# Ten blocks of softmax rows through TensorE instead of eighteen, the rest through the transposing DMA

## The chip, the cores and the metric

The kernel runs on all 8 cores of one Trainium2 chip, with the same program on each. Every core takes half of one of the 4 sequences (2048 tokens of 4096), so no core waits for another. The metric is the device time in microseconds of the slowest core; the kernel before has a median of 521.34 us over 3 runs (520.84 to 522.25).

## The reference

One transformer layer with post-norm, input x of 4 x 4096 x 1024 in float32:

```
q = x @ Wq + bq   (16 heads of 64)      k, v = x @ Wk + bk, x @ Wv + bv   (2 key/value heads of 64)
scores = q . k over a window of 256 positions around each query     (no scaling)
out    = softmax(scores) @ v                                        -> 1024 columns
x = layernorm(x + out @ Wo + bo)
r = sigmoid(xr @ W_r^T), k = relu(xk @ W_k^T)^2, with xr, xk = mu * x + (1 - mu) * x_previous_token
x = layernorm(x + r * (k @ W_v^T))
```

## The kernel before, in words

**Tiling.** A core works through 33 query blocks of 64 tokens. A block sees 320 key positions and has 4 steps j = 0 to 3; one step is one score tile for each of the two key/value heads (4 query heads of each, laid out so that 128 rows are 2 heads x 64 tokens). Steps are numbered n = 4b + j, so there are 132 of them, and 172 slots in all, since the feed-forward part runs on behind.

**One step.** TensorE makes the scores (`qk`, L231, and the masks, L237) in one of two pairs of PSUM banks; VectorE takes the maximum (L529); ScalarE takes exp and the sums (L383) and writes the rows P to `p16`; VectorE multiplies them by the reciprocal sums (`normalise`, L534 and L541) once for two steps, a *pair*, and signals `s_nm`. For P @ V the rows have to be transposed into `pt`: a pair is 2 key/value heads x 5 tiles of 128 x 128.

**The two ways to transpose.** For blocks below `BT` TensorE does it: the units T (first head) and t (second head) are 5 transposes each into a bank of `pm` (L255); ScalarE copies T to `pt` (L397), VectorE copies t (L553). Block b has its units at the slots 4b + 2 (T), 4b + 3 (t), 4b + 4 (T) and 4b + 5 (t). From `BT` on SyncE issues one transposing DMA from `p16` to `pt` for each pair, at its slots 4b + 1 and 4b + 3 (`p_transpose`, L739), behind the wait for `s_nm`.

**Order of the work.** Five streams, one for each engine, run through the same slots; each is strictly in order. In slot n TensorE issues `qk(n + 1)`, then the slot's units, then `av(b)` (P @ V, L344) if n = 4b + 7. `plan_units` is the list of units: projections K, V, q of the five groups of 512 tokens (L270, L276), W (transposes of V, L262), o (the output projection, L289, at slots 8 tau + 9 and + 10), T/t, and from slot 62 on the feed-forward units k (L301), r (L309), v (L319), 12 in every 13 slots, of eight half-tiles h. All units take the three banks of `pm` in turn: unit u waits until unit u - 3 has been copied out.

VectorE in slot n: the maximum of step n + 1, `normalise` in slots 4b + 1 and 4b + 3, the token mix of half-tile h (`shift_diff` L591 and L595, `mix` L602 and L604, eight slots from 52 + 13h), then the copies of the slot's units (L553, L557, L565). ScalarE in slot n: exp of step n + 1, the output of attention (`ao_out`, L441), layer-norm pieces (L464, L469), then its units.

**Queues.** GpSimd issues all loads (float32 in memory, bf16 in the chip): it walks the slots too, three loads in four slots up to slot 59 (L627 inputs, L708, L714 `w16kf`, L716, L722 `w16r`, L724 `w16vf`), with layer-norm arithmetic and the residual loads (L698) between. SyncE issues, in the order of the slots, the transposing DMAs of P, those of the layer's rows y into `yT` (L747: y(0) and y(1) at slot 48, y(2) at 50, y(3) at 61, y(4) at 63, later two in every 13 slots), and the stores of the output (L767). `shift_diff(0)`, VectorE's slot 52, waits for y(0), y(1) and y(2) to have landed; `y_transpose` for y(2) itself waits on SyncE until y(1) has landed, and `shift_diff(1)`, slot 65, needs y(3) and y(4):

```
def y_transpose(tau, par, col, before):
    e.wait_ge(s_y, tau + 1)
    if before >= 1:
        e.wait_ge(d_yT[par], 16 * before)
```

`av(b)` waits for `pt`: for the copies of the T/t units of pair 1 below `BT`, for the two DMAs from `BT` on. `exp_step` of block b + 2 waits until block b's rows have been read from `p16`.

Of the kernel before, what the change touches and what calls it, by code (L numbers as in the profile page):

```python
# [27 lines left out]
QLO = (128, 0, 0, 0, 0)  # L28
QHI = (512, 512, 512, 512, 192)
GSLOT = (None, 8, 24, 36, 48)  # L30
BT = 18


def plan_units():
# [17 lines left out]
    for n in range(NSLOT):  # L52
# [7 lines left out]
        b, i = divmod(n - 2, 4)  # L60
        if 0 <= b < BT and n > 2:
            if n == 3:
# [47 lines left out]
def build_nc():  # L110
# [107 lines left out]
    def value_group(b):  # L218
        return min((b // 2 + 2 + b % 2) // 4, 4)

    def tensor(e):
# [103 lines left out]
        def av(b):  # L325

            r, k = b % 2, b // 2
            if b < BT:
                e.wait_ge(s_ea, ACT_COUNT[INDEX[("T", b, 1)]])
                e.wait_ge(s_ed, DVE_COUNT[INDEX[("t", b, 1)]])  # L330
            else:
                e.wait_ge(d_pt[r][0], 16 * ((b - BT) // 2 + 1))
                e.wait_ge(d_pt[r][1], 16 * ((b - BT) // 2 + 1))
            e.wait_ge(s_ed, DVE_COUNT[INDEX[("W", value_group(b), 1)]])
# [36 lines left out]
    def scalar(e):  # L371
# [3 lines left out]
        def exp_step(n):  # L375
            b, j = divmod(n, 4)
            e.wait_ge(s_mx, n + 1)
            if 2 <= b < BT + 2 and j % 2 == 0:
                e.wait_ge(s_mm, INDEX[("t", b - 2, j // 2)] + 1)
            if b >= BT + 2 and j % 2 == 0:  # L380
                e.wait_ge(d_pt[b % 2][j // 2], 16 * ((b - BT) // 2))
# [499 lines left out]
```

## Time and profile before

| | |
|---|---|
| median of 3 runs | 521.34 us |
| the profiled execution | 521.47 us, its span 519.9 us (slowest core, core 3) |
| spans of the 8 cores | 516.7 to 519.9 us |
| mean granted TensorE clock, core 3 | 0.953 |
| TensorE matmul / VectorE / ScalarE busy | 445.9 / 317.5 / 333.9 us |
| DMA | 48.25 MB; GpSimd's queue 27.7% and SyncE's 23.0% of the 16 engines' span |

The span runs from the first to the last instruction of the core; the time of the execution is 1.6 us longer. PE is TensorE's matmuls, PEld its weight loads, DVE VectorE, ACT ScalarE, POOL GpSimd, SP SyncE, SPq SyncE's DMA queue. A granted clock of 1.00 is 2.4 GHz, 0.50 is 1.2 GHz. In this execution slot 42, the first that the change touches, begins at about 149 us, slot 52 at 178, slot 62 at 207, slot 74 at 250 us.

### The profile page before, as it was taken

The numbers are of one execution on the slowest core, as the hardware profiler recorded it, in microseconds if no ns is written. First come the engines' busy times: TensorE is split into PE (matmuls) and PEld (weight loads), VectorE is DVE, ScalarE is ACT, GpSimd is POOL, SyncE is SP. The second block draws the span as 40 slices with busy tenths as digits, with TensorE's granted clock in tenths as the row PEclk, the third lists the DMA queues.
The fourth block names the chain that finished last, engine by engine and source line by source line (L and its number), as shares of the span: only waits on it lengthen the run. The fifth ranks groups of instructions, "written<-read, shape, count | busy, mean of one in ns | idle before, by whom it ended". The sixth has DMA issues, their size and how long they took to land.

```text
span 519.9 us, 10503 instructions; the slowest of 8 cores (516.7 to 519.9 us)
## 1 busy us (share of the span) xinstructions
PE 445.9 (86%) x3052; PEld 221.5 (43%) x3052; DVE 317.5 (61%) x793; ACT 333.9 (64%) x847; POOL 113.0 (22%) x298
## 2 busy tenths in 40 slices
PE   0778999999899877999969699978979789999990
PEld 0333444444445444544533353352435335454640
DVE  0046775565655787579775949873966795555421
ACT  0266869686868776766693669395749658536543
POOL 3222124030403231010130312040213022330303
PEclk9996999999999979899998989997989999999996
DMA  7999439956536483101573644383667438203112
GB/s 95 165 161 191 62 46 61 205 74 110 93 41 105 76 125 63 42 2 40 83 160 58 116 99 113 71 160 105 90 74 153 92 37 228 47 1 101 42 41 81
DMA packets 71448, 48.25 MB, mean 93 GB/s; under 512 B 59104, under 2 KB 60256, under 8 KB 71392
## 3 DMA queue, kind: packets, MB, share of 16 engines
q0 software_dynamic: 11632, 24.88, 27.7%
q1 hardware_dynamic: 59760, 22.70, 23.0%
q8 instruction: 26, 0.43, 0.4%
q14 instruction: 30, 0.25, 0.2%
HBM read 40.85 MB, written 8.39 MB: 95 GB/s over the span
## 4 chain that ended last, share of the span: by engine, by line
PE 62%; ACT 12%; DVE 9%; issue 8%; DMA 5%; POOL 1%; ACTq 0%; SPq 0%; DVEq 0%; POOLq 0%
PE pm L289 13%; PE pm L276 9%; PE pm L309 8%; PE pm L319 8%; PE pm L301 7%; ACT p L383 5%; PE po L344 5%; PE psc L231 4%; DVE nmax L529 4%; PE pm L255 3%; PE pm L291 2%; DMA bufq<-wq 2%; DMA bufx<-xt 2%; PE pm L270 2%; DVE p L541 2%
## 5 line engine op out<-in xcount | busy, mean ns | idle before, releaser
L383 ACT ACTIVATE p<-psc,nmax 128x320 bf16<-128x320 f32 x264 | 138.1, 535 | 93.0 <-DVE nmax L529 92.2
L529 DVE TENSOR_REDUCE nmax<-psc 128x2 f32<-128x640 f32 x132 | 108.1, 821 | 90.8 <-PE psc L237 90.3
L289 PE MATMUL pm<-w16o,ao 128*128 128x512 bf16 x272 | 68.3, 396 | 19.4 <-ACT ao L441 17.7
L541 DVE TENSOR_SCALAR p<-p,rall 128x320 bf16<-128x320 bf16 x264 | 62.6, 300 | 7.7 <-DVE rall L534 0.7
L276 PE MATMUL pm<-bufx,bufq 128*128 128x512 bf16 (+2 forms) x320 | 65.2, 349 | 1.7 <-DMA bufq<-wq 1.7
L301 PE MATMUL pm<-bufx,w16kf 128*128 128x256 bf16 x512 | 64.1, 282 | 0.6 <-ACT vt L429 0.6
L309 PE MATMUL pm<-w16r,bufx 128*128 128x512 bf16 x256 | 61.4, 388 | 1.5 <-ACT vt L429 0.9
L319 PE MATMUL pm<-w16vf,bufq 128*128 128x512 bf16 x256 | 59.7, 380 | 0.1
L383 ACT ACTIVATION_READ_ACCUMULATOR p<-psc,nmax 128x1 f32 x264 | 55.6, 210 | 0.0
L301 PEld LDWEIGHTS pm<-bufx,w16kf 128*128 128x128 bf16 x512 | 49.7, 101 | 12.4 <-issue 5.5
L231 PE MATMUL psc<-k,qy 64*128 64x320 bf16 x264 | 41.7, 313 | 10.3 <-ACT p L383 10.1
L289 PEld LDWEIGHTS pm<-w16o,ao 128*128 128x128 bf16 x272 | 25.2, 100 | 52.5 <-issue 28.2
L565 DVE SCALAR_TENSOR_TENSOR zx<-pm,zx 128x512 f32<-128x512 f32 x34 | 23.5, 690 | 37.9 <-PE pm L291 37.9
L676 POOL TENSOR_TENSOR st<-st 128x1 f32<-128x1 f32 x17 | 5.6, 327 | 179.5 <-ACT junk L464 179.5
L276 PEld LDWEIGHTS pm<-bufx,bufq 128*128 128x128 bf16 x320 | 28.4, 100 | 30.7 <-issue 10.6
L571 DVE SCALAR_TENSOR_TENSOR zb<-bufq,pm 128x512 f32<-128x512 f32 x32 | 21.8, 684 | 29.5 <-PE pm L319 24.6
L255 PE MATMUL pm<-ident_s,p 128*128 128x128 bf16 x360 | 33.4, 226 | 7.5 <-ACT qy L421 5.6
L309 PEld LDWEIGHTS pm<-w16r,bufx 128*128 128x128 bf16 x256 | 23.7, 99 | 32.0 <-issue 8.8
L344 PE MATMUL po<-pt,v 128*64 128x256 bf16 (+1 forms) x396 | 37.2, 292 | 0.0
L319 PEld LDWEIGHTS pm<-w16vf,bufq 128*128 128x128 bf16 x256 | 23.1, 97 | 28.8 <-issue 3.7
L255 PEld LDWEIGHTS pm<-ident_s,p 128*128 128x128 bf16 x360 | 23.6, 101 | 22.5 <-issue 18.1
L433 ACT ACTIVATE bufq<-pm 128x512 f32<-128x512 f32 x32 | 19.0, 602 | 21.3 <-PE pm L309 21.3
(80 smaller groups left out, 568.1 us busy)
## 6 DMA issues: line engine op xcount, KB each, us to landing
zx<-xres POOLq DMA_DIRECT2D x17, 512.0 KB, 5.6
out<-zb SPq DMA_DIRECT2D x16, 512.0 KB, 3.1
bufx<-xt POOLq DMA_DIRECT2D x16, 256.0 KB, 8.5
bufq<-wq POOLq DMA_DIRECT2D x4, 512.0 KB, 11.3
w16o<-wo POOLq DMA_DIRECT2D x8, 256.0 KB, 11.3
w16kf<-wkf POOLq DMA_DIRECT2D x8, 256.0 KB, 9.2
w16r<-wr POOLq DMA_DIRECT2D x8, 256.0 KB, 6.8
w16vf<-wvf POOLq DMA_DIRECT2D x8, 256.0 KB, 8.2
```

Source lines behind the costliest of these rows:

```text
L231: e.matmul(psc[:, 2 * (n % 2) + g, 0:320], qb[64 * g:64 * g + 64, b + 1, 2 * j:2 * j + 2, :], k16[64 * g:64 * g + 64, 64 * b:64 * b + 320] ...
L255: mm = e.transpose(pm16[:, bank, 128 * c:128 * c + 128], src[:, 128 * c:128 * c + 128], eye)
L276: mm = e.matmul(pm[:, bank, 0:QHI[a] - QLO[a]], wq[b // 2][:, kc, 128 * (b % 2):128 * (b % 2) + 128], xt[:, a % 2, kc, QLO[a]:QHI[a]], sta ...
L289: e.matmul(pm[:, bank, :], ao[:, a % 2, kc, :], w16o[:, kc, 512 * b:512 * b + 512], start=(kc == 0), stop=False)
L301: mm = e.matmul(pm[:, bank, 256 * j:256 * j + 256], w16kf[:, kc, 128 * dc:128 * dc + 128], xk[a % 2][:, kc, :], start=(kc == 0), stop=(kc ...
L309: mm = e.matmul(pm[:, bank, :], xr[(a // 2) % 2][:, kc, 128 * (a % 2):128 * (a % 2) + 128], w16r[:, kc, 512 * b:512 * b + 512], start=(kc ...
L319: mm = e.matmul(pm[:, bank, :], kact[(a // 2) % 2][:, kc, 128 * (a % 2):128 * (a % 2) + 128], w16vf[:, kc, 512 * b:512 * b + 512], start=( ...
L344: mm = e.matmul(po[64 * g:64 * g + 64, :].rearrange("p (s k q) -> p k s q", k=2, q=128)[:, kind, :, :], v16[lo:hi, (b + kind) % 2, vc, 64 ...
L383: a = e.activation(p16[:, b % 2, j // 2, g, j % 2, :], psc[:, 2 * (n % 2) + g, 0:320], AF.Exp, bias=nmax[:, n % 4, g:g + 1], accum_out=sal ...
L529: e.tensor_reduce(nmax[:, n % 4, :], psc[:, 2 * (n % 2):2 * (n % 2) + 2, 0:320], mybir.AxisListType.X, ALU.max, negate=True).then_inc(s_mx, 1)
L541: t = e.tensor_scalar(part, part, rall[:, b % 2, r:r + 1], None, ALU.mult)
L565: e.scalar_tensor_tensor(z, src, 1.0, z, ALU.mult, ALU.add, accum_out=st1[:, a % 2, b:b + 1]).then_inc(s_ed, 1)
```

## The change

One constant. The units T and t exist for the blocks 0 to 9 instead of 0 to 17; the blocks 10 to 17 go by SyncE's transposing DMA, as 18 to 32 do before. Every wait that depends on `BT` follows it. Nothing else is edited; since the units are counted through, the bank of `pm` that each later unit takes shifts.

```
@@ -28,7 +28,7 @@
 QLO = (128, 0, 0, 0, 0)
 QHI = (512, 512, 512, 512, 192)
 GSLOT = (None, 8, 24, 36, 48)
-BT = 18
+BT = 10
```

## Rows read from the trace of the kernel before

**Rows 1.** The page: busy time by engine, and the chain by engine

```profile
PE 445.9 (86%) x3052; PEld 221.5 (43%) x3052; DVE 317.5 (61%) x793; ACT 333.9 (64%) x847; POOL 113.0 (22%) x298
PE 62%; ACT 12%; DVE 9%; issue 8%; DMA 5%; POOL 1%; ACTq 0%; SPq 0%; DVEq 0%; POOLq 0%
```

**Rows 2.** Windows by stage: window, its length, busy by engine, clock, DMA share, GB/s

```profile
151.00:178.00 27.00, 26.22 (x207) 12.98 (x207) 16.66 (x46) 19.85 (x54) 5.50 (x14) 1.00 0.46 79
178.00:207.00 29.00, 21.42 (x200) 13.08 (x196) 24.27 (x65) 20.72 (x60) 8.64 (x21) 0.88 0.60 92
207.00:252.50 45.50, 42.94 (x310) 22.00 (x312) 33.46 (x82) 30.51 (x82) 5.28 (x15) 0.96 0.15 37
294.40:339.00 44.60, 40.51 (x267) 19.47 (x264) 32.97 (x82) 29.22 (x79) 7.23 (x22) 0.96 0.44 104
```

**Rows 3.** Timeline of TensorE: a T unit and what follows; L301 at both clocks

```profile
159.49 0.44 PE L255 MATMUL pm<-ident_s,p 128*128 128x128 bf16 x5
159.86 0.31 PE L231 MATMUL psc<-k,qy 64*128 64x320 bf16 x2
...
207.59 3.11 PE L301 MATMUL pm<-bufx,w16kf 128*128 128x256 bf16 x16
...
215.02 1.91 PE L301 MATMUL pm<-bufx,w16kf 128*128 128x256 bf16 x16
```

**Rows 4.** The tile pt: ns min/median/max, first and last start; its DMAs' landing

```profile
L553 DVE COPY pt<-pm x36: 476/486/493, 39.3 to 248.8; 128x640 bf16<-128x640 bf16 x36
L739 SPq DMA_TRANSPOSE pt<-p x30: 1320/1340/2137, 248.4 to 444.1; - x30
...
DMA to landing us min/median/max: 3.3/3.6/6.0
```

**Rows 5.** Timeline of VectorE, slots 47 and 52 to 57

```profile
164.06 0.94 DVE L541 TENSOR_SCALAR p<-p,rall 128x320 bf16<-128x320 bf16 x4
...
178.66 0.81 DVE L529 TENSOR_REDUCE nmax<-psc 128x2 f32<-128x640 f32 x1
179.39 0.18 DVE L591 COPY yT<-yT 128x8 bf16<-128x8 bf16 x1
...
182.83 0.94 DVE L541 TENSOR_SCALAR p<-p,rall 128x320 bf16<-128x320 bf16 x4
183.69 0.48 DVE L602 SCALAR_TENSOR_TENSOR bufx<-bufx,cols_s,yT 128x256 bf16<-128x256 bf16 x1
...
184.48 0.48 DVE L553 COPY pt<-pm 128x640 bf16<-128x640 bf16 x1
...
192.53 0.82 DVE L529 TENSOR_REDUCE nmax<-psc 128x2 f32<-128x640 f32 x1
193.27 0.17 DVE L534 RECIPROCAL rall<-sall 128x4 f32<-128x4 f32 x1
...
207.34 0.81 DVE L529 TENSOR_REDUCE nmax<-psc 128x2 f32<-128x640 f32 x1
```

**Rows 6.** Landing of y's DMA, issued at 80.6, 89.6, 111.0, 182.9, 250.0 us

```profile
DMA to landing us min/median/max: 13.4/13.4/13.4
DMA to landing us min/median/max: 15.3/15.3/15.3
DMA to landing us min/median/max: 9.3/9.3/9.3
DMA to landing us min/median/max: 7.9/7.9/7.9
DMA to landing us min/median/max: 3.1/3.1/3.1
```

**Rows 7.** The same windows' view over the burst of loads in slots 46 to 50

```profile
160.00:174.00 14.00, 13.22 (x101) 6.54 (x98) 8.02 (x20) 10.11 (x29) 2.63 (x5) 1.00 0.88 150
```

**Rows 8.** Timeline of TensorE: o units that wait for ScalarE's copy of attention's output

```profile
218.10 1.89 PE L289 MATMUL pm<-w16o,ao 128*128 128x512 bf16 x8 [0.88 <-ACT ao L441]
271.68 2.35 PE L289 MATMUL pm<-w16o,ao 128*128 128x512 bf16 x8 [3.27 <-ACT ao L441]
```

## What the change was predicted to do

> **What bounds the kernel now.** I read the page first: TensorE's matmuls are busy 445.9 of 519.9 us, 86% of the span, and the chain of waits that ended last runs 62% through TensorE, with ScalarE at 12% and VectorE at 9% [rows 1]. So TensorE is the bound, but not everywhere. Then the windows by stage, cut where the work changes, for the slots that the change touches (42 to 73) and for a later stretch that already works as all of them would [rows 2]:
> - Stage A, slots 42 to 51, q projections with a T or t unit each: TensorE 26.22 of 27.00 us. It is the bound.
> - Stage B, slots 52 to 61, small projections beside the first token mix: TensorE only 21.42 of 29.00, VectorE 24.27. VectorE is nearly full, TensorE starves and falls to a mean clock of 0.88.
> - Stage C, slots 62 to 74, the first feed-forward half-tile: TensorE 42.94 of 45.50. The bound again.
> In the same rows the DMA engines are busy 0.46, 0.60 and 0.15 of the time. "Thinly spread" holds for C; in A and B the loads come in bursts, 0.88 over the 14 us from 160 to 174 us [rows 7].
>
> **What goes from TensorE.** 8 blocks x 2 pairs x 2 heads are 32 units of 5 transposes, 160 in all. One unit takes from 159.49 to 159.86 us, 0.37 us of TensorE's stream (its busy time of 0.44 overlaps the next instruction) [rows 3]: 10 units in A are 3.7 us, 10 in B another 3.7, 12 in C are 4.4. With them go 16 copies on ScalarE and 16 on VectorE of 486 ns [rows 4], 0.40 us each in VectorE's stream (from 184.48 to the next maximum at 184.88, a pitch that I take over for all of them). In A and C these lie beside TensorE's work and pay nothing themselves; in B, VectorE's five (2.0 us) are on the path.
>
> **What comes.** 16 transposing DMAs on SyncE, 1.34 us of its queue each and 3.3 to 6.0 us from issue to landing where they are used today, median 3.6 [rows 4]. `av(b)` comes in slot 4b + 7 and pair 1 is issued at VectorE's slot 4b + 3, which leaves about four slots, 8.5 us at A's and B's new pace (27 us for 10 slots, less 3.7, is 2.3 a slot, less the time of `normalise`). At 3.6 us that is hidden; it would not be at more than 8.5. The price under load stands in no row for P itself, so I bound it: below by 3.3, above by the y transposes issued while loads were in flight. Those landed after 13.4, 15.3, 9.3 and 7.9 us, against 3.1 for one with the DMA engines to itself, though a y carries only 8 tiles where P has 10 [rows 6].
>
> **The queue that they are moved past.** SyncE is in order. Today nothing stands before y(0), y(1), y(2), so they go out as early as 80.6, 89.6 and 111.0 us [rows 6] and `shift_diff(0)` finds them landed at 179.39 us. With the change y(0) and y(1) stand behind block 11's pair 1 and y(2) behind block 12's pair 0, and y(2) also waits on SyncE for y(1) to land. Step by step: the scaling of block 11's pair 1 ends at 164.06 + 0.86 = 164.9 us [rows 5]; five T/t units lie ahead of that point, so it moves to 163.05. SyncE then issues P (1.34), y(0) (1.3), and y(1) at 165.7 us. That is in the middle of the burst, which begins a little earlier too, and behind two transposes in the same queue, so the loaded rows apply: 9.3 to 15.3 us [rows 6], landing between 175.0 and 181.0; I take 12.3, the middle, 178.0. Then y(2) is issued and lands 3.1 to 7.9 us later [rows 6]; I take 4.5, since most of the burst is over: 182.5, with ends at 178.1 and 188.9. VectorE wants it at 179.39 - 3.7 = 175.7. So VectorE stands for 2.4 to 13.2 us, taken as 6.8, rounded to 7.0. Behind it in VectorE's order stands every later maximum, so ScalarE's exp, then TensorE's `qk(56)`, wait with it. P of block 12 pair 1 is held on SyncE by the same wait, and lands near 184; its `av` is at slot 55, later than that.
>
> **A rule weighed.** What the rows show: the same transpose takes 3.1 us alone and 9.3 to 15.3 beside loads [rows 6]. The Trainium skill ("DMA: Bandwidth & Descriptors", "Rules for kernel authors") says that a transpose next to ordinary DMAs needs nothing, and that spreading transfers over issuing engines gains no bandwidth because all of them share the same 16 DMA engines and interleave. The second half is the trace's behaviour; the first, read as advice on timing, would leave the stall out and give the sum of the first rival. The skill ("VectorE: DVE Perf Modes", "The three transpose paths") also prices a 128 x 128 bf16 transpose at 1309 ns by DMA and 390 ns by TensorE: an estimate from it is 13.1 us for a pair's ten tiles, which would put a wait before every `av`. The trace disagrees on both numbers (3.6 us for ten, 0.37 for five), so the sum goes by the trace.
>
> **The sum.** A: -3.7 us. B, from the maximum at 178.66 to the one at 207.34, takes 28.7 us [rows 5]. VectorE's own work there without the t copies: 10 maxima at 0.74 (192.53 to 193.27) = 7.4; 5 `normalise` at 1.13 (0.27 for the reciprocal, 0.86 from 182.83 to 183.69) = 5.6; 8 slots of mix at 0.80 (183.69 to 184.48) = 6.4; `shift_diff` from 179.39 to 181.02 = 1.6; two sums of o at about 0.7 = 1.4: together 22.4. I add 1.0 for the two slots at the end where ScalarE holds TensorE, and the 7.0: 30.4, so B costs +1.7. C: -4.4, and two things take part of it back: the o units wait for ScalarE's copy (0.88 us today [rows 8]) and a T unit stood in the slot between, so two such waits grow by up to 0.4 each, +0.8; and `shift_diff(1)` waits for y(4), which now goes behind block 15's pair 1. Today 6.0 us lie between `normalise` and that point, and two slots there lose 0.37 each, so 6.0 us of P's issue and y's landing become visible for about +0.8. Last, +1.0 for `av` of blocks 11 and 13, whose DMAs run beside the loads of A and B (0 by the 3.6 us, 5 each by the 13.4). Sum: -3.7 + 1.7 - 4.4 + 0.8 + 0.8 + 1.0 = -3.8 us. Behind slot 74 the code is the same and the gain is carried to the end. The profiled execution took 521.47 us, 0.13 over the median of the runs, so against the median: 521.34 - 3.8 = 517.5 us.
>
> On the clock: after a starved stretch TensorE works at 1.2 GHz for a while. The first k unit takes 3.11 us where a later one takes 1.91 [rows 3], 1.2 us that are already paid before. I expect it paid again, and once more inside B, where TensorE has slack.
>
> **Rivals.**
> 1. *No stall.* y(1) and y(2) land in time, because the burst moves or the queues share well. For it: y at 182.9 took only 7.9 us [rows 6]. Against it: the two issues are in series and need 165.7 + 3.1 + 3.1 = 171.9 at the very best, 175.7 is the limit, and the burst fills the DMA engines to 0.88 [rows 7]. Time: A -3.7, B 23.4 - 28.7 = -5.3, C -2.8: 521.34 - 11.8 = 509.5 us.
> 2. *Slower: the load-time transposes decide.* If y(1) takes the upper price, 15.3, and y(2) 7.9, the stall is 13.2 instead of 7.0 (+6.2), and block 13's P, issued in B where loads fill the DMA engines to 0.60 already [rows 2], takes 13.4, 5 us more than the 8.5 of cover (+4 beyond the 1.0). Sum -3.8 + 10.2 = +6.4: 527.7 us. It decides from a stall of about 11 us on. For it: three of the four loaded rows are 9.3 or more with a single transpose in the queue, and here there are three or four. Against it: the loads at hand at 165 us are fewer than at 80.
> 3. *Given back elsewhere.* The stretch that already works by DMA, slots 88 to 100, has the same mix of units as C and takes 44.6 us against C's 45.5 [rows 2], only 0.9 less, not 4.4; there the o units wait for ScalarE up to 3.27 us and the next ones run at the low clock [rows 8]. If C gains 0.9 and not 2.8, the sum is -1.9: 519.4; with a stall of 8.5 instead of 7, 520.9, no change. Against it: that stretch carries ScalarE's second layer norm, which C hardly has.
>
> **How the numbers follow.** A measurement here tells about 0.3% (1.6 us) from no change. Forecast 0.45, with its own range 513.5 to 521.5; rival 1 0.17; rival 2 0.26; rival 3 0.12. Faster: 0.34 of the forecast, 0.17 and 0.04 = 0.55. Same: 0.10, 0.07 and 0.01 of rival 2 = 0.18. Slower: the rest, 0.27. The range that leaves a tenth out on each side reaches most of the way to both ends: 510.5 to 526.5.
>
> **What would show it.** L255 x200 instead of x360; slots 42 to 51 shorter by 0.37 us each. A wait of L591 on the DMA into `yT` of about 7 us near 176 us, with y(1) landing about 12 us after its issue; TensorE's clock at 0.5 behind it; no such wait means rival 1. Slots 62 to 74 in about 42.7 us, with waits of L289 on L441 of 1.3 us. Waits of L344 on the DMA into `pt` of 5 us would mean rival 2. The prediction is wrong if y(1) lands before 171 us, if TensorE's slots in A do not shorten, or if a wait appears behind slot 74 that is not there today.

## The result, and the profile after

The changed kernel is slower, by 1.6%: a median of 530.16 us over 4 runs (526.07 to 532.63). Its ratio to the kernel before is 1.0155, with a 95% interval of 1.0115 to 1.0196. The forecast was 517.5 us, the range ended at 526.5. Now and then an execution of any version runs with one die or both at a lower clock and takes some per cent longer; these are left out of every time and ratio below.

First the page of the changed kernel (core 3, the slowest again): span, busy time by engine, the slices of TensorE, of the granted clock and of the DMA engines, the two DMA queues, the chain by engine.

```profile
span 529.3 us, 10103 instructions; the slowest of 8 cores (516.5 to 529.3 us)
PE 441.1 (83%) x2892; PEld 214.0 (40%) x2892; DVE 310.4 (59%) x777; ACT 324.0 (61%) x831; POOL 111.0 (21%) x298
PE   0778999999899357789888899987979888999990
PEclk9997999999799668699998979998989898999997
DMA  7998527381939979755563455375537439103011
q1 hardware_dynamic: 80752, 27.94, 29.6%
q0 software_dynamic: 11632, 24.88, 27.5%
PE 53%; ACT 11%; DMA 11%; DVE 11%; issue 8%; SPq 4%; POOL 1%; ACTq 0%; DVEq 0%; POOLq 0%
```

TensorE has 160 matmuls less than in [rows 1] and is 4.8 us less busy, yet the span is 9.4 us longer. The DMA's share of the chain went from 5% to 11%, and SyncE's queue, absent before, holds 4%. The hole stands in slices 14 to 16 (one slice is 13.2 us, so 172 to 212 us): TensorE at 3, 5 and 7 tenths, its clock at 6, 6 and 8, the DMA engines at 9, 7 and 9.

The windows by stage, as in [rows 2], with cuts at this kernel's own stage limits (up to the first late `av`, up to the first k unit, and the first feed-forward half-tile):

```profile
149.00:172.60 23.60, 23.49 (x150) 9.85 (x148) 12.62 (x35) 17.49 (x51) 5.56 (x14) 1.00 0.64 93
172.60:217.70 45.10, 22.87 (x167) 12.47 (x165) 23.66 (x62) 18.25 (x57) 7.33 (x21) 0.70 1.00 131
217.70:260.40 42.70, 39.29 (x252) 18.59 (x248) 31.24 (x78) 27.03 (x77) 5.01 (x15) 0.96 0.66 95
```

In the middle window TensorE works 22.87 of 45.10 us at a mean clock of 0.70 while the DMA engines are busy all the time (1.00). Who waits for what there is in the timelines of TensorE and VectorE:

```profile
172.62 0.34 PE L262 MATMUL pm<-ident_s,vt 128*128 128x128 bf16 x3
181.81 1.77 PE L344 MATMUL po<-pt,v 64*64 64x256 bf16 x12 [8.85 <-DMA pt<-p]
...
184.00 1.46 PE L276 MATMUL pm<-bufx,bufq 128*128 128x192 bf16 x8
...
187.51 0.83 PE L276 MATMUL pm<-bufx,bufq 128*128 128x192 bf16 x8
...
212.94 1.77 PE L344 MATMUL po<-pt,v 64*64 64x256 bf16 x12 [4.11 <-DMA pt<-p]
...
217.50 0.45 PE L231 MATMUL psc<-k,qy 64*128 64x320 bf16 x2 [1.93 <-ACT p L383]
217.99 3.48 PE L301 MATMUL pm<-bufx,w16kf 128*128 128x256 bf16 x16
```

```profile
161.75 0.82 DVE L529 TENSOR_REDUCE nmax<-psc 128x2 f32<-128x640 f32 x1 [1.30 <-PE psc L237]
...
184.18 0.82 DVE L529 TENSOR_REDUCE nmax<-psc 128x2 f32<-128x640 f32 x1 [8.85 <-PE psc L237]
190.15 0.19 DVE L591 COPY yT<-yT 128x8 bf16<-128x8 bf16 x1 [5.15 <-DMA yT<-qy]
...
218.60 0.81 DVE L529 TENSOR_REDUCE nmax<-psc 128x2 f32<-128x640 f32 x1
```

Three waits on the DMA: `av` of block 11 for 8.85 us, the token mix for y for 5.15, `av` of block 13 for 4.11. All eight cores have these three: 4.2 to 11.1 us for block 11, 2.5 to 6.1 for y, 2.3 to 6.0 for block 13. The lines at 161.75, 184.18 and 218.60 are the same instructions as those at 163.05 (the first of slot 47, 1.01 us before the L541 shown), 178.66 and 207.34 in the kernel before [rows 5].

Where P was late is seen in SyncE's queue. Its timeline:

```profile
163.84 10.31 SPq L739 DMA_TRANSPOSE pt<-p  x1
174.24 6.13 SPq L747 DMA_TRANSPOSE yT<-qy  x1
```

And by the view of the tile `pt`, for block 11's two transposes, issued at 159.6 and 163.8 us, how long the issue held the queue (min, median, max in ns) and how long they took to land:

```profile
L739 SPq DMA_TRANSPOSE pt<-p x2: 1732/6019/10306, 159.6 to 163.8; - x2
DMA to landing us min/median/max: 17.6/18.3/18.9
```

The two land after 18.9 and 17.6 us, where [rows 4] has 3.3 to 6.0. The second also holds SyncE for 10.31 us instead of 1.34, so that y(0) is issued only at 174.2, and y(0) holds it for 6.13 more. From there the y transposes land after 8.2, 3.3 and 6.1 us: y is late because it is issued late. The loads beside them, by the view of the DMA queues from 160 to 176 us (median us to landing at the end of a line):

```profile
q0 software_dynamic: 963, 2.02, 83.2%
q1 hardware_dynamic: 1508, 0.38, 22.4%
...
zx<-xres POOLq DMA_DIRECT2D x1, 512.0 KB, 12.6
w16r<-wr POOLq DMA_DIRECT2D x2, 256.0 KB, 12.5
w16vf<-wvf POOLq DMA_DIRECT2D x2, 256.0 KB, 12.8
pt<-p SPq DMA_TRANSPOSE x2, 18.3
```

GpSimd's queue (q0) has 83.2% of the engines' time and 2.02 MB, SyncE's (q1) 22.4% and 0.38 MB; a single pair of P is 0.33 MB. The disturbance also differs from core to core: core 4 waits 7.2 us in all for `pt` and spans 516.5 us, no longer than before; cores 5 and 7 wait 14.0 and 14.5 us and span 528.2 and 527.5. The wait does not order them all: core 6 waits 7.7 us and spans 525.3; what else parts them stands below, behind slot 74.

### The profile page after: what moved, and what is told of

It reads as the page before. It is cut to its first block, busy times and chain, and to the rows that moved or that the text cites. A ratio compares the mean times of both kernels' runs of the same rounds, so it can differ in the third digit from the quotient of the medians.

```text
span 529.3 us, 10103 instructions; the slowest of 8 cores (516.5 to 529.3 us)
## 1 busy us (share of the span) xinstructions
PE 441.1 (83%) x2892; PEld 214.0 (40%) x2892; DVE 310.4 (59%) x777; ACT 324.0 (61%) x831; POOL 111.0 (21%) x298
## 4 chain that ended last, share of the span: by engine, by line
PE 53%; ACT 11%; DMA 11%; DVE 11%; issue 8%; SPq 4%; POOL 1%; ACTq 0%; DVEq 0%; POOLq 0%
PE pm L289 11%; PE pm L276 8%; PE pm L309 8%; PE pm L319 7%; DMA yT<-qy 5%; PE pm L301 5%; PE po L344 4%; ACT p L383 4%; DVE nmax L529 4%; PE psc L231 3%; DMA bufq<-wq 3%; DMA pt<-p 3%; SPq L739 2%; DVE p L541 2%; PE pm L255 2%
## 5 line engine op out<-in xcount | busy, mean ns | idle before, releaser
L289 PE MATMUL pm<-w16o,ao 128*128 128x512 bf16 x272 | 71.1, 409 | 19.8 <-ACT ao L441 19.6
L276 PE MATMUL pm<-bufx,bufq 128*128 128x512 bf16 (+2 forms) x320 | 68.3, 363 | 0.8 <-DMA bufq<-wq 0.8
L541 DVE TENSOR_SCALAR p<-p,rall 128x320 bf16<-128x320 bf16 x264 | 62.5, 300 | 7.5 <-DVE rall L534 0.5
L301 PE MATMUL pm<-bufx,w16kf 128*128 128x256 bf16 x512 | 63.7, 281 | 0.6 <-ACT vt L429 0.6
L231 PE MATMUL psc<-k,qy 64*128 64x320 bf16 x264 | 42.4, 319 | 17.7 <-ACT p L383 17.5
L301 PEld LDWEIGHTS pm<-bufx,w16kf 128*128 128x128 bf16 x512 | 49.4, 101 | 13.1 <-issue 6.4
L344 PE MATMUL po<-pt,v 128*64 128x256 bf16 (+1 forms) x396 | 39.1, 304 | 13.0 <-DMA pt<-p 13.0
L276 PEld LDWEIGHTS pm<-bufx,bufq 128*128 128x128 bf16 x320 | 29.9, 104 | 31.4 <-issue 11.6
L344 PEld LDWEIGHTS po<-pt,v 128*64 128x64 bf16 (+1 forms) x396 | 20.2, 113 | 34.5 <-issue 30.0
L231 PEld LDWEIGHTS psc<-k,qy 64*128 64x128 bf16 x264 | 13.2, 94 | 48.8 <-issue 42.9
L433 ACT ACTIVATE bufq<-pm 128x512 f32<-128x512 f32 x32 | 18.9, 600 | 20.3 <-PE pm L309 20.3
## 6 DMA issues: line engine op xcount, KB each, us to landing
w16o<-wo POOLq DMA_DIRECT2D x8, 256.0 KB, 11.7
```

Of the source, the lines that this page charges most:

```text
L231: e.matmul(psc[:, 2 * (n % 2) + g, 0:320], qb[64 * g:64 * g + 64, b + 1, 2 * j:2 * j + 2, :], k16[64 * g:64 * g + 64, 64 * b:64 * b + 320] ...
L276: mm = e.matmul(pm[:, bank, 0:QHI[a] - QLO[a]], wq[b // 2][:, kc, 128 * (b % 2):128 * (b % 2) + 128], xt[:, a % 2, kc, QLO[a]:QHI[a]], sta ...
L289: e.matmul(pm[:, bank, :], ao[:, a % 2, kc, :], w16o[:, kc, 512 * b:512 * b + 512], start=(kc == 0), stop=False)
L301: mm = e.matmul(pm[:, bank, 256 * j:256 * j + 256], w16kf[:, kc, 128 * dc:128 * dc + 128], xk[a % 2][:, kc, :], start=(kc == 0), stop=(kc ...
L344: mm = e.matmul(po[64 * g:64 * g + 64, :].rearrange("p (s k q) -> p k s q", k=2, q=128)[:, kind, :, :], v16[lo:hi, (b + kind) % 2, vc, 64 ...
L541: t = e.tensor_scalar(part, part, rall[:, b % 2, r:r + 1], None, ALU.mult)
```

## Experiments

Times are medians, and each ratio is to the kernel before run beside it, with its 95% interval. The kernel before had a median of 521.3 us beside the change, 521.5 beside e1 to e3, 523.4 beside e5 to e8 and 521.8 beside e9 to e12, so kernels of different groups are compared by their ratios and not by their medians.

| kernel | us | ratio | interval |
|---|---|---|---|
| the change | 530.16 | 1.0155 | 1.0115 to 1.0196 |
| e1, no weight loads in the stretch | 514.58 | 0.9867 | 0.9833 to 0.9900 |
| e2, y early | 523.54 | 1.0052 | 1.0030 to 1.0074 |
| e3, 15 blocks by TensorE | 518.60 | 0.9943 | 0.9917 to 0.9968 |
| e5, e2 with small pieces | 523.65 | 1.0018 | 0.9995 to 1.0042 |
| e6, 12 blocks, y early, loads early | 516.93 | 0.9879 | 0.9851 to 0.9907 |
| e7, the same with 10 blocks | 519.63 | 0.9933 | 0.9906 to 0.9961 |
| e8, before without weight loads | 522.35 | 0.9975 | 0.9959 to 0.9991 |
| e9, 12 blocks, y early, old loads | 519.27 | 0.9946 | 0.9925 to 0.9966 |
| e10, 12 blocks, y behind, loads early | 516.10 | 0.9885 | 0.9860 to 0.9910 |
| e11, 18 blocks, loads early | 522.31 | 1.0008 | 0.9989 to 1.0026 |
| e12, e6 again | 515.83 | 0.9874 | 0.9822 to 0.9926 |

**e1: take the loads away.**

```
             if 16 <= piece < 19:                                   (GpSimd; pieces 23 to 27 likewise)
-                e.dma_start(w16r[:, piece - 16, :], wr_in.ap()[piece - 16]).then_inc(d_wr, 16)
+                pass
...
             if 28 <= piece < 36:
-                e.dma_start(w16vf[:, piece - 28, :], wvf_in.ap()[piece - 28]).then_inc(d_wvf, 16)
+                pass
```

On TensorE the waits for `d_wr` and `d_wvf` go, and the r and v units read `w16kf`. The kernel leaves W_r and W_v out, so its result is not that of the layer.

> The changed kernel without the 16 loads of w16r and w16vf (the r and v units read w16kf instead, so W_r and W_v are left out of the result). Theory L (the transposes are late because loads are in flight): the waits of av on the DMAs of P (8.9 and 4.1 us), the 5.2 us of the token mix on y and SyncE's blocked 10.3 us go, only the residual loads disturb; 10 to 12 us below the kernel before, 510 to 513 us. Rival Q (SyncE's own queue holds too many transposes there, 1.3 us of issue and 3.3 to 4.6 us of landing each, in series with the y transposes): the waits stay within 2 us of what they are, time 526 to 531 us.

Measured 514.58 us, ratio 0.9867: 1.3% below the kernel before and 2.9% below the changed one. In the profile no core has a wait of `av` on `pt` at all, and the token mix finds y landed on all eight although y(0) to y(2) still stand behind P. The landing of P on core 3:

```profile
DMA to landing us min/median/max: 3.3/3.6/5.8
```

The longest landing of P over the cores is 5.7 to 8.9 us. Rival Q is out: SyncE's queue held the same instructions in the same order and nothing waited for `pt`. The gain is 7 us where 10 to 12 were expected: core 3 spans 508.9 us, 11.0 less than in the kernel before, but core 1 is the slowest here, with 514.9. So it is shown that P and y were late because the loads were in flight. The sum of what their absence should give is not met on core 1. One part is TensorE's clock: behind the same wait of 1.63 us core 1's o unit at 401.65 takes 2.60 us at a lower clock, core 3's 1.89, and again at 429.20; two such stretches cost 3.2 us in the changed kernel (below, behind slot 74). The rest is not traced.

**e8: the control for e1**, the same edit to the kernel before.

> The kernel before (18 blocks by TensorE) without the loads of w16r and w16vf, the r and v units reading w16kf (W_r and W_v left out). A control: if loads cost time only by delaying transposes, the time stays at 520.5 to 522 us. Rival: loads slow the engines or the granted clock for themselves, and this is 3 us or more faster.

Measured 0.9975 (0.9959 to 0.9991), about 1.3 us. So of e1's 7 us some 1.3 belong to the loads as such, and about 5.6, the difference of the two ratios, to the change when nothing disturbs it.

**e2: undo the reordering on SyncE.**

```
 for n in range(NSLOT):                       (SyncE)
+            if n == 38:
+                y_transpose(0, 1, 128, 0); y_transpose(1, 0, 0, 0); y_transpose(2, 0, 128, 1)
```

(and y(0) to y(2) left out of their old slots)

> The changed kernel with y(0), y(1), y(2) issued at SyncE's slot 38, before any transpose of P stands in the queue. The prediction's own step (the y transposes moved behind P cost the time): the token mix finds y landed, 5.2 us come back, and P of block 12 is no longer held up; av of block 11 waits as before, since its two DMAs were issued ahead of y: 522 to 526 us. Rival (the waits overlap, so that what y no longer costs the transposes of P do): under 2 us, 528 to 530 us.

Measured 523.54 us, ratio 1.0052: 6.6 us less than the changed kernel by the medians, 1.0% (5.4 us) by the ratios, as its theory said. Core 3 still waits for P: `av` of block 11

```profile
179.22 1.76 PE L344 MATMUL po<-pt,v 64*64 64x256 bf16 x12 [7.87 <-DMA pt<-p]
```

and its longest landing is 19.7 us. So the y order, the step that the prediction put first, cost time, about as much as it was priced at; it was not the larger one. Without it the change is still slower than before.

**e3: move only the blocks that have the DMA engines to themselves.** `BT = 15`.

> TensorE transposes for blocks 0 to 14, the DMA from block 15, whose first DMA is issued at slot 61, after the last weight load. Theory L: no wait on P or y beyond 1 us, 12 units of 0.37 us leave stage C, of which 2.4 us were kept in the changed kernel: 518 to 519.5 us, 2 to 3.4 us below the kernel before. Rival Q: the same, since no y stands between them. Rival G (given back behind stage C, where the changed kernel lost 1.4 us): 520 to 522 us.

Measured 518.60 us, ratio 0.9943, some 3 us below the kernel before, as the theory had it. No core waits for `pt`; the landings of core 3 stand below. Twelve units at 0.37 us are 4.4 us, of which 3 arrive.

```profile
DMA to landing us min/median/max: 3.3/3.6/7.0
```

**e4: the disputed cost by itself.** A kernel with nothing but DMAs: for each load shape three transposes of 128 x 1280, each waited for, the first issued once the first of 12 loads has landed. In short form:

```
for k in range(5):                      # alone, 2 KB, 1 KB, 512 B, 4 KB
    if k: e.wait_ge(d_f[k], 16)         # SyncE; GpSimd issues the 12 x PARTS[k] loads of stage k
    for i in range(3):
        e.dma_start(dst[k][:, i, :, :], rows[:, :], transpose=True).then_inc(d_t[k][i], 16)
        e.wait_ge(d_t[k][i], 16)
```

> No part of the layer: per stage, three transposing DMAs of 128 x 1280, one after the other, on SyncE's queue; alone, then beside 12 loads of 128 x 1024 on GpSimd's queue written in pieces of 2 KB, 1 KB and 512 B, and unconverted in 4 KB. Theory P (an engine takes one packet of each queue in turn, 80 transposing packets to an engine, 0.19 us for a load packet of 2 KB): 3.3 us alone, 16 to 19 beside 2 KB, 9 to 11 beside 1 KB, 6 to 8 beside 512 B, 16 to 19 beside 4 KB. Rival F (the two queues share the engines' time in halves): 5 to 6.5 us beside all four. Rival S (the loads slow every access equally, whatever their pieces): the same long landing beside all four.

Landings on core 1, stage by stage. A load of the 2 KB stage reads float32 and writes bf16 in pieces of 2 KB; that of the 4 KB stage writes float32. In these two stages only the first transpose fell beside loads, in the other two more than one did:

```profile
L49 SPq DMA_TRANSPOSE alone<-rows x3: 1336/1347/1354, 3.7 to 10.7; - x3
DMA to landing us min/median/max: 3.3/3.4/3.5
L49 SPq DMA_TRANSPOSE load2k<-rows x3: 1339/1349/4880, 22.7 to 45.4; - x3
DMA to landing us min/median/max: 3.4/3.4/19.2
L49 SPq DMA_TRANSPOSE load1k<-rows x3: 1345/2757/2815, 55.5 to 80.8; - x3
DMA to landing us min/median/max: 3.4/9.7/15.5
L49 SPq DMA_TRANSPOSE load<-rows x3: 1477/1821/2939, 90.5 to 108.1; - x3
DMA to landing us min/median/max: 7.8/9.6/11.4
L49 SPq DMA_TRANSPOSE load4k<-rows x3: 1238/1326/4922, 129.3 to 151.9; - x3
DMA to landing us min/median/max: 3.3/3.3/19.1
```

The tile named `load` is that of the 512 B stage. A transpose that takes 3.4 us alone takes 19.2 beside 2 KB pieces (18.7 to 20.9 over the cores), 19.1 beside 4 KB (17.7 to 20.0), 15.5 and 9.7 beside 1 KB, and 7.8 to 11.4 beside 512 B (5.6 to 11.7). The first one of the 2 KB stage also held SyncE's queue for 4.88 us (3.8 to 6.8 over the cores), with no other transpose in flight. Over its whole time, 22.7 to 41.9 us, and then over two microseconds of it, 36 to 38, the two queues moved (packets, MB, share of the engines):

```profile
q0 software_dynamic: 1476, 2.67, 89.4%
q1 hardware_dynamic: 1312, 0.33, 11.8%
...
q0 software_dynamic: 192, 0.36, 96.4%
q1 hardware_dynamic: 192, 0.05, 17.9%
```

Two things make the 19.2 us. From 22.7 to 27 us not one packet of the transpose passes, while 277 of the loads do. Alone the gap is about 1 us; it is 4.5 us beside 1 KB (55.5 to 60), 4.2 beside 4 KB (129.3 to 133.5), 3.6 for the second transpose beside 512 B (98.4 to 102) and 1.5 for the first. After it the queues take turns packet by packet: 192 to 192 here, and on the other seven cores the two counts of these two microseconds lie within 5% of each other. A transpose moves 0.33 MB in 1312 packets of 256 B, so it gets few bytes beside one that moves 2 KB in each. That bears out theory P for the part behind the gap; the gap was in no theory, and no run shows what makes it.

What a turn costs is the time for which a load packet holds its engine. By the shares and counts while the first transpose was in flight, an estimate is 0.19 us at 2 KB, 0.18 at 4 KB, 0.12 at 1 KB and 0.07 at 512 B. That is why 4 KB pieces cost no more than 2 KB pieces.

Over whole transposes the counts of the smaller pieces are not equal: beside 512 B 1305, 2308 and 2677 load packets to 1312 for the three transposes, beside 1 KB 1976 for the first. The equal sum of the first of these is chance: from 94 to 96 us it is 182 to 943. For 512 B the turns are seen in e5 below. Rivals F (5 to 6.5 us everywhere) and S (the same everywhere) are out. P's own figure for 512 B, 6 to 8 us, was somewhat low. The Trainium skill ("DMA: Bandwidth & Descriptors", "Queues, rings and completion order") states the arbitration: each DMA engine goes round its queues packet by packet. The prediction did not weigh that sentence. By the counts behind the gap this trace agrees. The Trainium skill counts several descriptors to a packet in that section; whether the trace's packets are the same ones, no run here shows.

**e5: the same mechanism inside the kernel.** e2 with each load of `w16r` and `w16vf` issued as four.

```
+        def quarters(dst, src, c, s):
+            for p in range(4):
+                e.dma_start(dst[:, c, 256 * p:256 * p + 256],
+                            src.ap()[c, :, 256 * p:256 * p + 256]).then_inc(s, 16)
```

> As the changed kernel with y early, and each of the 16 loads of w16r and w16vf issued as four of a quarter of the columns, so that a packet carries 512 B instead of 2 KB; the same bytes. Theory P (one packet of each queue in turn): P's DMAs beside loads land after 7 to 12 us instead of 15 to 19, the waits of av shrink from 8 to under 3 us: 517 to 521 us. Rival S (what counts is the bytes that the loads move, not their pieces): waits as they are, 523 to 526 us. Rival G (GpSimd's issue time, 36 to 48 us more, pushes loads or layer norms late): over 526 us.

Measured ratio 1.0018 (0.9995 to 1.0042) against e2's 1.0052 (1.0030 to 1.0074). The intervals overlap, so a gain is possible but not shown. The longest landings of P are 13.4 to 15.1 us over the cores where e2 has 13.0 to 19.7, not the 7 to 12 expected, and the waits of `av` sum to 4.0 to 8.8 us against 5.5 to 10.1. The expectation failed by its size, and the trace shows in part why. Core 3 issues the two transposes of block 11's pair 1 and block 12's pair 0 at 163.0 and 167.5 us. From 164 to 170 us only 141 transposing packets pass against 1008 of the loads (the DMA queues' view shows 128 packets of 2 KB or more among them, from the residual load, which kept its large pieces). From 176 to 178 us:

```profile
q0 software_dynamic: 531, 0.24, 88.5%
q1 hardware_dynamic: 532, 0.13, 48.2%
```

The turns are there at 512 B too, on all eight cores within 5%. Small pieces shorten them, but no such gain is seen in the stretch before. In the changed kernel it is the same with 2 KB: from the issue of block 11's pair 0 at 159.6 to 163.8 us 199 load packets pass and no transposing one, and from 170 to 174 us 371 to 373. There a third stretch is added: from 176 to 180 us only 44 load packets pass and yet no more than 663 transposing ones, which hold the engines for 135% of the time. Turns with the loads do not explain that stretch, and it stays open; two transposes and a y are in the queue by then. Rival G (late loads) did not show.

**e6 and e7: move the loads instead.** One piece in every slot from 12 to 47, y early, `BT = 12` in e6, 10 in e7.

```
-            piece = 3 * ((n - 12) // 4) + (n - 12) % 4 if n >= 12 and (n - 12) % 4 < 3 else -1
+            order = [*range(9), 13, 14, 15, *range(9, 13), 16, 17, 18, *range(23, 28), *range(19, 23), *range(28, 36)]
+            piece = order[n - 12] if 12 <= n < 48 else -1
```

> DMA from block 12, y early, and the 36 load pieces at one in every slot from 12 to 47 instead of three in four up to slot 59, the weights ahead of the inputs where the order allows it. Theory L: from slot 49 on only residual loads are in flight, no wait on P over 1 us, 24 units of 0.37 us gone, of which 60 to 80% is kept: 514 to 517 us. Rival (the denser loads make the inputs late for TensorE before slot 48): 520 us and more, with waits on DMA into bufx.

> The same denser loads with the change's BT = 10. Theory L: blocks 10 and 11 still issue P beside the last weight loads, so a wait of 2 to 8 us at av of block 11 remains: 516 to 521 us, slower than the version with block 12. Rival (BT alone counts, more blocks by DMA are better once the second burst is gone): below the version with block 12, 512 to 514 us.

e6: 516.93 us, ratio 0.9879. No core waits for `pt`; on core 3 all 42 transposes land in 7.3 us or less:

```profile
L740 SPq DMA_TRANSPOSE pt<-p x42: 1239/1340/2657, 171.2 to 437.3; - x42
...
DMA to landing us min/median/max: 3.3/3.5/7.3
```

e7: 519.63 us, ratio 0.9933, slower than e6 by 0.5% (the intervals just touch), although it takes 8 more units from TensorE: the first blocks again meet weight loads, and `av` of block 11 waits on core 3:

```profile
177.44 1.77 PE L344 MATMUL po<-pt,v 64*64 64x256 bf16 x12 [4.89 <-DMA pt<-p]
```

Both as the theory has it; the rival that only the number of blocks counts is out.

**e9, e10, e11, e12: e6 with one of its three parts left out at a time, and e6 once more.** e9 keeps the old pace of the loads, e10 puts y(0) to y(2) back at slots 48 and 50, e11 is the kernel before with the new pace alone (so without y early as well), e12 is e6 again.

> DMA from block 12, y early, the loads at their old pace (three in four slots up to 59). It splits the last result: does the version with block 12 gain by leaving out the first burst (blocks 10 and 11) or by moving the loads? Theory L: P of block 13 and 14 is issued beside the second burst, av of block 13 waits 2 to 4 us, 24 units gone otherwise: 0.5 to 1% slower than the same kernel with early loads, 518 to 521 us. Rival (only the first burst counts): as fast as with early loads, 515 to 517 us.

> DMA from block 12 and early loads, but y(0) to y(2) at their old slots 48 and 50. Theory L: with no weight load in flight and one transpose of P before y(2), the token mix waits 0 to 2 us: within 0.4% of the kernel with y early, 516 to 519 us. Rival (the order on SyncE costs by itself, loads or not): 3 us or more of wait, 519 us and more.

> The kernel before (18 blocks by TensorE) with the denser loads alone. A control for the version with block 12. Theory L: TensorE still does all transposes, so the loads' place does not matter: within 0.3% of the kernel before. Rival: the denser loads bring a gain of their own (1% and more), and the blocks moved to the DMA less than thought.

> DMA from block 12, y early, denser loads once more, beside the three kernels that each lack one of these parts: 1.0 to 1.4% below the kernel before, and not slower than any of the three.

e9: 0.9946. Block 11 is TensorE's again, and the wait stands at block 13, which meets the second burst: 2.5 to 6.4 us over the cores, where the theory had 2 to 4. Core 3:

```profile
204.29 1.76 PE L344 MATMUL po<-pt,v 64*64 64x256 bf16 x12 [6.43 <-DMA pt<-p]
```

e10: 0.9885 (0.9860 to 0.9910), not to be told from e12's 0.9874 (0.9822 to 0.9926). With block 12 the first to go by DMA, only y(2) stands behind a transpose of P, so this is a weak test of the order; the stronger one is e1, where all three stand behind P and nothing waits for them. Without weight loads in flight y's place on SyncE costs nothing in either. The transpose of y(2) in e10 lands in

```profile
DMA to landing us min/median/max: 3.2/3.2/3.2
```

e11: 1.0008 (0.9989 to 1.0026): the new pace brings nothing while TensorE transposes. The blocks on the DMA alone bring 0.5% (e9), the loads' pace alone nothing; so the 1.2% of e6 and e12 need both, and y early is not needed there. This is the fastest version that does the whole computation, 1.2% below the kernel before and 2.7% below the changed one by the ratios.

## Why the prediction was wrong, step by step

The forecast was a gain of 3.8 us, the profiled execution has a loss of 9.4 (spans 519.9 and 529.3). The difference is 13.2 us.

- **A, -3.7 us of units:** right, up to where the wait begins. From the o unit at 149.10 to the last scores of the stage at 175.64 are 26.5 us in the kernel before; in the changed one, from 149.60 to 172.32, they are 22.7: -3.8. `L255` is at x200. That the stage starts 0.5 us later than before is not the change's doing: up to 137 us the same code ran 2.5 us ahead, and one stretch at the low clock took that back (a q unit of 3.60 us at 139.16 where the kernel before has 1.90).
- **`av` waits, +1.0 us: this is the step that failed.** "+1.0 for `av` of blocks 11 and 13" was 8.85 + 4.11 = 13.0 us, 12 more, against the 13.2 that are missing. By the step's own bounds, 0 to 5 us for each, block 11 lies outside. The cover was right: 8.5 us were assumed, and from the issue at 163.84 to the end of TensorE's other work at 172.96 are 9.1. What was mis-sized is the landing under load, 17.6 us for the pair that was waited for, where the step took a value near the 3.6 us of [rows 4] and 13.4 as its upper bound. The y rows, the only ones beside loads, were the nearest in kind; the same text used them for y and hardly for P. Their longest is 15.3 us for 8 tiles [rows 6], and scaled to P's 10 tiles it is 19.1. That this is close to what came may be chance, since no run varies the size.
- **SyncE's issue, 1.34 us each:** wrong under load. One P took 10.31 us of the queue and one y 6.13.
- **y stalls the token mix, 7.0 us:** right place, and 5.15 us measured, but not by the way that was forecast, so the near value is luck. The forecast had y(1) issued at 165.7 and landing after 12.3 us. It was issued at 180.5 and landed after 3.3; it was late because SyncE was held by the issue of P and of y(0). Most of that delay was hidden, since VectorE came to `shift_diff(0)` late as well, behind `av` of block 11. The two waits were costed as if each stood alone. e2 prices the order at 1.0% of the time.
- **B:** from 184.18 to 218.60 are 34.4 us, where 30.4 were forecast from 28.7. VectorE's own work is as forecast, 22.6 us to 22.4. Its waits are 5.15 us for y instead of 7.0, 4.06 behind `av` of block 13, and 2.65 in four small ones instead of 1.0.
- **C, -2.8 us:** from 218.60 to the first k unit of the next half-tile at 260.70 are 42.1 us, against 45.4 from 207.34 to 252.75: -3.3 us, so this held. The rival that C would give back all but 0.9 was wrong; e3, which does C alone, keeps 3 us.
- **Behind slot 74, 0:** the remainder of the sum, 9.4 - 5.5 - 5.7 + 3.3, is 1.5 us more. TensorE's clock is behind it. The wait for attention's output is the same in both kernels, but in the changed one the units after it run at the low clock for a while (the first line is the kernel before, the second the changed one):

```profile
408.07 1.89 PE L289 MATMUL pm<-w16o,ao 128*128 128x512 bf16 x8 [1.63 <-ACT ao L441]
414.75 2.60 PE L289 MATMUL pm<-w16o,ao 128*128 128x512 bf16 x8 [1.63 <-ACT ao L441]
```

The next o unit is 1.6 us later for it (412.34 and 420.60 instead of 419.02). The same happens once more at 442.29, again for 1.6 us; smaller gains elsewhere leave 1.5. In the changed kernel it happens on cores 3, 5, 6 and 7, the four with the longest spans, and not on 0, 1, 2 and 4; in the kernel before on cores 0 and 5. So it is not bound to the change, and how it falls out moves a core by some 3 us. Why the clock falls on one core and not on another is not shown.

The rival that did come true is the second, at 527.7 us: the load-time transposes decide. Its mechanism was right, and so was its block 13 (5 us in all there, 4.11 here). That its total is within 2.5 us of the measured one is partly luck, for it had the large term on y, 13.2 us where 5.15 came, and nothing on block 11, where 8.85 came. Its chance of 0.26 was low for what the text already had: the two rows of 13.4 and 15.3 us spoke for it, and the step that turned it away, that the loads at hand would be fewer, was argued and in no row. The prediction had also read the burst of 0.88 in a stage with a mean share of 0.46 [rows 7], and used it for y; block 11's last transpose is issued in that same burst, and its cover of 9 us is shorter than the 14 us of the burst.

## What to carry to other kernels

Before work is moved to a DMA queue, price the DMA by rows in which it ran beside the same other transfers, and hold that against the cover; the median landing in a quiet stretch says nothing about a stretch with loads. A mean DMA share hides bursts: look at windows as long as the cover. When small-packet transfers (transposes) and large ones meet, keep them apart in time: here the loads moved to where TensorE still transposes, with the switch at block 12, turned +1.6% into -1.2%.

## What the runs showed of the hardware

- A transposing DMA of 0.33 MB took 3.4 us alone and 18.7 to 20.9 us beside loads in pieces of 2 KB. For more than the first 4 us none of its packets passed; then one passed for each packet of the other queue (192 to 192 in e4 at 2 KB, 531 to 532 in e5 at 512 B).
- Pieces of 4 KB delayed it no more than pieces of 2 KB (19.1 and 19.2 us).
- Under load the issue itself is held: 10.31 us in the layer kernel, and 4.88 in e4 with no other transpose in flight, where 1.34 is usual. Whatever stands behind it in that engine's order is late too.
- TensorE's clock fell behind the waits: after 8.85 us of waiting the next matmuls of 192 columns took 1.46 us for eight, and 0.83 once the clock was back; over the stretch the mean was 0.70 of 2.4 GHz. Behind one and the same wait of 1.63 us it fell on some cores and not on others.
